# Between two expert layers: normalisation offsets move from GpSimd to VectorE, and the last weight chunks are split earlier

**Trace summary.** The page is one execution under the profiler, slowest core; times in us unless marked ns, Lnnn a source line. Parts: engine busy times, 40 slices in busy tenths (PEclk is TensorE's granted clock), DMA queues, the critical chain, the costliest instruction groups (busy, mean ns, idle before and its releaser), DMA issues.

```text
span 756.6 us, 17932 instructions
## 1 busy us (share of the span) xinstructions
PE 572.3 (76%) x6556; PEld 516.8 (68%) x6556; DVE 563.2 (74%) x1064; ACT 390.5 (52%) x606; POOL 423.1 (56%) x382
## 2 busy tenths in 40 slices
PE   5858689999999661589882455405999999999990
PEld 4637689898898550477661344305999999999990
DVE  2982569999998858488753677686888888888860
ACT  1753437777786540598760466730535444453540
POOL 7574368888988632765513887344254544545331
PEclk9977689999999975699988577656999999999996
DMA  8301001212212222699674233152133232333322
GB/s 278 105 4 29 29 2 36 66 42 71 65 44 71 71 81 79 179 278 269 199 219 146 78 100 89 36 167 57 30 45 56 45 53 49 48 54 44 44 22 22
DMA packets 38757, 64.36 MB, mean 85 GB/s; under 512 B 7665, under 2 KB 28786, under 8 KB 38418
## 3 DMA queue, kind: packets, MB, share of 16 engines
q1 hardware_dynamic: 27442, 42.71, 17.9%
q0 software_dynamic: 11232, 20.50, 14.1%
HBM read 45.74 MB, written 17.45 MB: 84 GB/s over the span
## 4 chain that ended last, share of the span: by engine, by line
PE 46%; DVE 23%; issue 8%; ACT 7%; POOL 7%; DMA 7%; DVEq 0%; SPq 0%; ACTq 0%; POOLq 0%
PE banks L1271 43%; DMA sorted_y<-slot_region 3%; POOL wb_region L596 2%; PE banks L1470 2%; DVE w_region L938 1%; DVE heads L930 1%; DVE w_region L943 1%; ACT w_region L707 1%; DMA out<-slot_region,lg 1%; POOL slot_region L564 1%; DVE w_region L1092 1%; DVE slot_region L1164 1%; DVE w_region L866 1%; POOL rv L503 1%; ACT w_region L683 1%
## 5 line engine op out<-in xcount | busy, mean ns | idle before, releaser
L1271 PE MATMUL banks<-w_region 128*128 128x128 f16 (+5 forms) x1948 | 175.5, 252 | 31.9 <-POOL w_region L555 12.1
L1271 PEld LDWEIGHTS banks<-w_region 128*128 128x128 f16 (+1 forms) x1948 | 161.5, 126 | 41.1 <-POOL w_region L555 12.4
L1271 PE MATMUL banks<-w_region,wb_region 128*128 (+1 forms) x1000 | 121.8, 278 | 10.9 <-DMA wb_region<-wk 6.8
L609 POOL DMA_INDIRECT out<-slot_region,lg x39 | 65.1, 1670 | 116.1 <-ACT slot_region L810 109.4
L1271 PEld LDWEIGHTS banks<-w_region,wb_region 128*128 128x128 f16 (+1 forms) x1000 | 101.1, 106 | 22.4 <-issue 7.4
L1271 PE MATMUL banks<-slot_region,staging 128*128 128x128 f16 x1872 | 112.7, 221 | 0.8 <-DVE staging L1137 0.7
L774 ACT ACTIVATE wb_region<-wb_region 128x1024 f32<-128x1024 f32 x39 | 41.3, 1058 | 133.0 <-DVE wb_region L1146 133.0
L1271 PEld LDWEIGHTS banks<-slot_region,staging 128*128 128x128 f16 x1872 | 107.9, 99 | 1.2 <-issue 1.2
L1137 DVE COPY staging<-w_region 128x2048 f16 x78 | 59.2, 761 | 35.9 <-PE banks L1271 35.2
L1271 PE MATMUL banks<-wb_region,w_region 128*128 (+1 forms) x344 | 54.8, 310 | 20.9 <-DVE slot_region L1164 11.2
L564 POOL DMA_INDIRECT slot_region<-normed_rows,index x46 | 47.4, 1030 | 33.0 <-PE banks L1470 19.7
(11 more groups left out here) (238 smaller groups left out, 1158.8 us busy)
## 6 DMA issues: line engine op xcount, KB each, us to landing
staging<-w_t SPq DMA_DIRECT2D x24, 512.0 KB, 4.9
sorted_y<-slot_region SPq DMA_DIRECT2D x23, 256.0 KB, 5.8
w_region<-w_t SPq DMA_DIRECT2D x8, 512.0 KB, 5.6
x_res<-x SPq DMA_DIRECT2D x4, 512.0 KB, 9.7
staging<-w_in SPq DMA_DIRECT2D x4, 512.0 KB, 3.6
normed_rows<-w_region SPq DMA_DIRECT2D x16, 128.0 KB, 1.7
staging<-w_out SPq DMA_DIRECT2D x4, 512.0 KB, 3.6
gated_rows<-wb_region SPq DMA_DIRECT2D x16, 128.0 KB, 2.4
```

Source lines behind the costliest of these rows:

```text
L609: g.indirect_dma_start(out=out, out_offset=bass.IndirectOffsetOnAxis(ap=back[:, j:j + 1], axis=0), in_=m.y[:, j % m.YB, 0, :], in_offset=N ...
L1271: return t.matmul(o, a, b, start=start, stop=stop)
```

**Timings so far.**

- time, median of 3: 760.09 us
- the profiled execution: 758.33 us, its span 756.6 us
- busy over the span: PE, DVE, ACT, POOL: 76%, 74%, 52%, 56%
- busy in 405 to 520 us: L479, POOL subtracts a late chunk, 4 times: 2135 ns each
- busy in 405 to 520 us: L507, POOL multiplies an offset, 26 times: 285 ns each

**Reference program.**

```python
x = x + _L0_xattn_ref(_layernorm(x), ctx, ...)   # attention over 77 context rows, 16 heads
x = x + _L0_ffn_ref(_layernorm(x), ...)          # experts 256 -> 256 -> 256
x = x + _L1_xattn_ref(_layernorm(x), ctx, W, b)  # x W1' + mean(ctx) W2' + b
x = x + _L1_ffn_ref(_layernorm(x), ...)          # experts 256 -> 1024 -> 256

def _layernorm(x, axis=-1, eps=1e-05):
    m = jnp.mean(x, axis=axis, keepdims=True)
    v = jnp.var(x, axis=axis, keepdims=True)
    return (x - m) / jnp.sqrt(v + eps)

# an expert layer
topk_prob, topk_idx = jax.lax.top_k(softmax(x @ router_w.T + router_b), 2)
for e in range(8):
    gate = jnp.sum(jnp.where(topk_idx == e, topk_prob, 0.0), axis=-1)
    y = y + gate[:, None] * (gelu(x @ w1[e].T + b1[e]) @ w2[e].T + b2[e])
```

**Patch.** GpSimd keeps the gathers and the powers of the loop. VectorE adds the epsilon for two normalisations in one operation and makes both offsets in one operation, after it has waited for the power in the same turn. ScalarE copies the columns of `ln2` ahead of the fp16 casts. The four late chunks are loaded and split behind the first expert layer, two ahead of the loop and two in its turns 2 and 3, with `split_lo` on VectorE, without ScalarE's second, scaled copy.

```diff
         def by_pool(k):
-            return k not in WITH_SLOTS and (k % 2 == 0 or k >= NCH - LATE)
+            return k < WITH_SLOTS.start and k % 2 == 0
...
+        pairs = rv[:, 0:2, :, :].rearrange("p n b k -> p (n b k)")
+        rows2_rstd, rows2_off = pairs[:, 0:4], pairs[:, 4:8]
+        pairs = mv[:, 0:2, :, :].rearrange("p n b k -> p (n b k)")
+        rows2_mv = pairs.rearrange("p (b o k) -> p b o k", b=2, o=2)
+        rows2_var = rv[:, 2, :, :].rearrange("p b k -> p (b k)")
...  # sync
+            for k in range(NCH - LATE + 2, NCH):
+                stage(k)
             for i in range(NT):
                 keep_rows(ln3, i)
-            for k in range(NCH - LATE + 2, NCH):
-                stage(k)
...  # GpSimd: rstd_both is removed
+            def power(n):
+                pool.wait_ge(sem("variances"), n + 1)
+                at = 2 * (n % 2)
+                g.tensor_tensor(rows2_rstd[:, at:at + 2], rows2_var[:, at:at + 2], neghalf[:, 0:1].to_broadcast([P, 2]),
+                                ALU.pow).then_inc(sem("powers"), 1)
...
             for s in range(NT + 5):
                 if s < NT:
                     gather_y(0, s, yg)
-                if 0 <= s - 5 and s - 2 < NT:
-                    rstd_both(s - 2, s - 5)
-                elif 0 <= s - 5:
-                    rstd(ln3, s - 5)
-                elif 0 <= s - 2:
-                    rstd(ln2, s - 2)
-            for k in range(NCH - LATE, NCH):
-                split_lo(k)
+                if s >= 2:
+                    power(s - 2)
...  # ScalarE
+            def norm_later(o, i, n):
+                act.wait_ge(sem("offsets"), n + 1)
+                if i >= 2:
+                    act.wait_ge(o.lo, i - 1)
+                k = 2 * (n % 2) + o.n - 2
+                s_.activation(o.full32[:, i % 2, :], X[:, i, :], ACT.Identity, bias=rows2_off[:, k:k + 1],
+                              scale=rows2_rstd[:, k:k + 1]).then_inc(o.full, 1)
...
+            for k in range(NCH - LATE, NCH - LATE + 2):
+                split_hi(k)
             for s in range(NT + 7):
+                if 0 <= s - 2 < 2:
+                    split_hi(NCH - LATE + s)
                 if 0 <= s - 5 < NT:
-                    norm(ln3, s - 5)
+                    norm_later(ln3, s - 5, s - 2)
                 if 0 <= s - 2 < NT:
-                    norm(ln2, s - 2)
+                    norm_later(ln2, s - 2, s - 2)
+                if 0 <= s - 3 < NT:
+                    columns(ln2, s - 3, "linear_done")
                 if 0 <= s - 5 < NT:
                     norm_hi(ln3, s - 5)
                 if 0 <= s - 2 < NT:
                     norm_hi(ln2, s - 2)
-                if 0 <= s - 3 < NT:
-                    columns(ln2, s - 3, "linear_done")
                 if 0 <= s - 6 < NT:
                     columns(ln3, s - 6, "logits_done", NT)
-            for k in range(NCH - LATE, NCH):
-                split_hi(k)
             route(1)
...  # VectorE
             slots_of_first()
+            for k in range(NCH - LATE, NCH - LATE + 2):
+                split_lo(k)
...
-                if 0 <= b < NT:
-                    if b >= 2:
+                n = s - 2
+                if 0 <= n < NT + 3:
...
+                    own = rows2_mv[:, n % 2]
...  # bn_aggr of ln3 and of ln2 into own[:, 1, :] and own[:, 0, :]; before, an epsilon was added to each
+                    dve.wait_ge(sem("dve_chain"), chain[0])
+                    if n >= 2:
+                        dve.wait_ge(sem("powers"), n - 1)
+                    v.tensor_scalar_add(rows2_var[:, 2 * (n % 2):2 * (n % 2) + 2], own[:, :, 1], LN_EPS).then_inc(
+                        sem("variances"), 1)
+                if 0 <= s - 2 < 2:
+                    split_lo(NCH - LATE + s)
                 if 0 <= s - 3 < NT:
                     norm_lo(ln2, s - 3)
                 if 0 <= s - 6 < NT:
                     norm_lo(ln3, s - 6)
+                if 0 <= n < NT + 3:
+                    dve.wait_ge(sem("powers"), n + 1)
+                    k = 2 * (n % 2)
+                    v.scalar_tensor_tensor(out=rows2_off[:, k:k + 2], in0=own[:, :, 0], scalar=-1.0,
+                                           in1=rows2_rstd[:, k:k + 2], op0=ALU.mult, op1=ALU.mult).then_inc(
+                        sem("offsets"), 1)
                 if 0 <= s - 9 < NT:
                     logits(1, s - 9)
```

More of the change, by code:

```diff
@@ L889, in split_lo @@
                 dve.wait_ge(sem(f"chunk_hi{k % 2}"), k // 2 + 1)
-                if k in WITH_SLOTS and k % 2 == 0:
+                if k >= WITH_SLOTS.start and k % 2 == 0:
                     dve.wait_ge(sem("chunk_lo0"), k // 2)
@@ L1237, in _ @@
                     stat_a = mark(v.bn_stats(st6[:, ln2.n, :], X[:, a, :]))
-                if 0 <= b < NT:
-                    if b >= 2:
+                n = s - 2
+                if 0 <= n < NT + 3:
+                    if 0 <= b - 2:
                         dve.wait_ge(ln3.full, b - 1)
[L1241 to L1255, removed]
+                    if 0 <= a - 2:
+                        dve.wait_ge(ln2.full, min(NT, a - 1))
+                    own = rows2_mv[:, n % 2]
+                    if 0 <= b < NT:
+                        dve.wait_ge(sem("dve_chain"), stat_b)
+                        stat_b = mark(v.bn_aggr(own[:, 1, :], st6[:, ln3.n, :]))
+                    if 0 <= a < NT:
+                        dve.wait_ge(sem("dve_chain"), stat_a)
+                        stat_a = mark(v.bn_aggr(own[:, 0, :], st6[:, ln2.n, :]))
+                    dve.wait_ge(sem("dve_chain"), chain[0])
[5 more added lines that the diff above has]
+                    split_lo(NCH - LATE + s)
                 if 0 <= s - 3 < NT:
```

**Effect.** The kernel now needs 1.6% less time.

The changed kernel takes 745.22 us (median of six runs, 743.0 to 746.31) where the kernel before takes 758.22 us (median of six, 754.16 to 760.15): a difference of 13.0 us. The ratio on record is 0.9843 (it is not the quotient of the two medians), with a 95% interval of 0.981 to 0.9876. The profiled execution took 745.61 us, its span is 743.9 us.

What follows compares the result with a forecast made beforehand. Between the expert layers, about 405 to 515 us, a chain over VectorE, GpSimd and ScalarE was taken to set the pace, with TensorE mostly idle. Sum: 760 - 7 - 3.5 + 1 = 750.5 us, range 744 to 757 us.

Steps and rivals of the forecast that it cites:

- The routing: Second routing, VectorE chain from 487 us: four operations held by GpSimd's subtractions shrink from 8.3 us, about 7 us off.
- The loop: Loop over row tiles between the expert layers: 0.25 us won on each 4.0 us turn, 3 to 4 us in all.
- VectorE's side of the turn: Loop turn: about 2.75 us from offset to variance, then about 1 us for power and signals, some 3.75 us.
- GpSimd's side: Loop turn: without the short multiplies, GpSimd needs about 3.5 us for two gathers and the power.
- What is given back: Late chunks' splits on VectorE: two free in its wait, two about 1.2 us each, half hidden, about 1 us lost.
- The column copy: ScalarE's earlier copy in the loop: takes off a wait that is not last for long; no separate size given.
- The way to a slower kernel: Loop: power behind a gather, VectorE waits 1.3 us more a turn, 14 us in all, about 768 us; slower given 0.06.

**Why the prediction was right.**

The kernel became faster by 13.0 us (758.22 to 745.22 us), and 9.5 were predicted (760 to 750.5), with 745.2 us near the lower end of the range of 744 to 757 us. Both mechanisms of the prediction were right. That the sum came as near as it did is in part luck: the loop won 3.75 us more than forecast, and 1.6 us more were given back, for a reason that the prediction did not have. The main cause is that GpSimd was relieved in two places where VectorE depended on it: its four subtractions no longer hold VectorE in the second routing (VectorE's serial run ahead of the second expert layer), which went from 28.3 to 21.1 us, and its offset multiplies no longer lengthen each turn of the loop between the expert layers, which went from 74.8 to 67.5 us. Of these 14.5 us, 2.6 us were given back ahead of the loop, where the gathered rows came later.

- **The routing: 7 us predicted, 7.24 measured.** The reading was that small VectorE operations which began inside a subtraction on GpSimd lasted until its end. With the late chunks' loads and splits moved and the loop left as before, the routing took 21.06 us. With four useless subtractions put into the changed kernel's routing it took 26.98 us, and four fills ahead of them held nothing. The Trainium skill, SBUF — State Buffer, section "Who interferes with whom", says that a VectorE instruction with two SBUF inputs contends with a GpSimd instruction that reads SBUF and not with one that only writes it. The trace agrees: the same operation took 2.15 us inside a subtraction and 0.29 us inside a fill.
- **The loop: 3.5 us predicted, 7.25 measured. This term was mis-sized.** Its mechanism was right: with the multiplies put back on GpSimd, and nothing else, the loop took 74.56 us and a turn 3.87 us, with GpSimd busy from end to end. The step that was mis-sized is VectorE's side of the turn, "about 2.75 us from offset to variance, then about 1 us for the power and its signals, some 3.75 us". The prediction does not show how it came to 2.75 us; a sum of durations gives about as much: in one turn of the changed kernel, from the offset (the operation that multiplies -mean by the power) to the operation ahead of the variance, they add up to 2.89 us. But VectorE's next operation often begins 0.04 to 0.09 us before the one ahead is shown to end, so the variance starts 2.28 us after the offset, the power 2.54 us after it, and the next offset 0.92 us later: 3.46 us. A turn thus won 0.55 us of 4.0 and not 0.25; over the twelve full turns this is 6.85 of the 7.25 us. GpSimd's side, forecast at about 3.5 us a turn, fits the 3.46 us.
- **What is given back: 1 us predicted, 2.6 measured; its cause was missed.** The prediction priced the two splits in the loop, which VectorE now does. They made the loop 0.5 us longer (67.54 us, and 67.03 us with the loop changed alone), which the loop's figure above contains. The 2.6 us came on top, ahead of the loop, from loading the last two chunks beside the first gathers: with those loads cut from 512 to 32 KB the first addition came 7.4 us after the first expert layer, and 9.8 us with the full loads. The Trainium skill, DMA: Bandwidth & Descriptors, section "Queues, rings and completion order", says that each DMA engine takes turns between the queues it has work for; the trace fits that, without showing the turns. What the full loads cost in the end is less: the whole stretch was 1.4 us shorter without them, since the first power stands behind six gathers on GpSimd, which then set its start, and the times (743.56 us without them) are not far enough apart to be told from noise.
- **The column copy "takes a wait off that is not last for long": right.** Put back alone, it changed the loop from 67.5 to 68.0 us. VectorE's 12.5 us of waiting for TensorE before the change looked like its target, but only 1.7 us of it are left with the copy back in its old place. With the copy ahead and the multiplies back on GpSimd, VectorE waits 4.2 us for TensorE and 11.9 us for ScalarE, and the loop is as long as before. So the wait was VectorE's spare time, which GpSimd's turn left it.
- **The way to a slower kernel, a power behind a gather each turn, did not come, by a thin margin.** VectorE waits 0.28 us a turn for the power. The gathers start when the last power has ended and are issued in 2.3 us, and the next variance is there 2.45 us after the offset. In that turn of the changed kernel the gathers end only 0.02 us before it, so the power finds GpSimd free.

The two parts add up in the profiles: each of the three stretches of the whole change is within 0.6 us of that of its part. By the times, the loop changed alone (748.42 us) won 10.6 us and the chunks moved alone (752.50 us) 5.7 us, 16.3 us together, where the whole won 13.0 us; the intervals are too wide to tell whether that is more than noise.

**What to carry to other kernels.**

When a VectorE operation on a few numbers takes as long as one on thousands, look at what GpSimd was doing at its start: the time shown can be a wait, and moving GpSimd's work out of the serial VectorE chain gave that time back in full here (7.24 of 7.25 us). In a loop between engines, write down the turn of each one as start-to-start distances of the trace, not as sums of durations; the engine whose turn has no wait in it sets the pace, and small operations on that engine are the ones to move. Loads that are brought forward into an idle stretch can delay the first transfer that the stretch waits for, as they did here by 2.3 us.

**What the runs showed of the hardware that was not expected.**

- VectorE operations that read a single tile on the chip waited for GpSimd's subtraction too: with four useless subtractions put into the changed kernel's routing, a COPY of 128x7 numbers took 1.78 us, a TENSOR_SCALAR of 128x8 1.98 us and a CAST of 128x8 1.97 us, where each takes 0.17 us. Three others began inside a subtraction and passed: a TENSOR_REDUCE (0.29 us at 490.99 us in the kernel before, in the second of two subtractions that lasted 4.25 us from 488.69 us), a memset of 128x1 (0.06 us at 485.89 us, beside the useless subtraction that began at 485.62 us), and, with the loop changed alone, an addition of one tile to what TensorE had accumulated (`banks`; 0.36 us at 490.75 us, in a subtraction of 2.18 us from 490.52 us). The Trainium skill, SBUF — State Buffer, section "Who interferes with whom", counts copy, cast and tensor_scalar among the operations that can hold the pair of ports shared with GpSimd in a two-port mode, and tensor_reduce not; the measured times fit, but no run here shows in which mode the operations ran.
- It works the other way round as well. While VectorE split a chunk (1.23 us), a power on GpSimd that began inside it took 1.64 us, against 0.88 us in a later turn; and, in the kernel with the last loads cut to 32 KB, a gather's issue that began inside such a split took 1.65 us, against 0.95 us for its neighbours. All of them in these kernels did so, and by one measure: the seven gather issues that began inside a split ended 0.82 to 0.84 us after it, and the nine powers of 128x2 numbers 0.59 us after it, wherever in the split they began. An iota, which reads nothing, took its 0.18 to 0.19 us inside a split.
